# Self-attention maxima placed by a generator that paces VectorE

## The edit

A function `pace` walks through the steps of all groups with a clock in TensorE columns. It has a cost for a VectorE reduction (160 columns and 2.47 for each column), for turns and outs, and for the trip of the shift rows, and places an entry of the stream before a score or value product when a bank is free by that clock; units may belong to a group up to two ahead. Ahead of a group's first scores it places entries until the shift rows have landed by its clock. TensorE, VectorE and ScalarE follow the list of entries, and the three banks are taken in turn. A turn stands after 2 units of the next group in place of 3. The wait for the next block's stacks moves from the first group of a block to the second. The counter `o_turned`, with TensorE's wait for its own turned outputs, is gone; ScalarE waits on `m_ready`.

```diff
@@ -107,9 +107,14 @@
     return views
 
-TURN_LAG = 3
-
-AHEAD = [(10, 10), (14, 14), (18, 18), (24, 24)]
+TURN_LAG = 2
+MAX_BANKS = 3
+
+SCORES_EXTRA, WEIGH_EXTRA = 12, 400
+MAX_START, MAX_COLUMN, MAX_DELAY, NEG_MAX = 160, 2.47, 560, 900
+ENTRY_COLUMNS = {"turn": (P, 1450), "out": (1030, 2300)}
+SHIFT_TRIP, COPY_TRIP = 7600, 1800
 
 def max_units(b):
@@ -121,6 +126,83 @@
         per = per if G % per == 0 else 1
         units += [[(h + n, r, b, keys, n * keys) for n in range(per)] for h in range(0, G, per)]
     return units
+
+def first_col(b, s):
+    return max(0, s - TPB * b) * P
+
+def pace(units, steps, order):
+
+    waiting = []
+    for k, (b, _) in enumerate(order):
+        mine = [("unit", k, n) for n in range(len(units[b]))]
+        if k:
+            mine.insert(TURN_LAG, ("turn", k - 1, 0))
+        waiting += mine
+    waiting.append(("turn", len(order) - 1, 0))
+    entries, due, read, outs = [], {}, [], []
+    landed, negated = {}, {}
+    now = 0
+
+    def out_is_next():
+        return bool(outs) and outs[0][1] <= now
+
+    def may_place(k):
+        return out_is_next() or bool(waiting) and waiting[0][1] <= k + 2
+
+    def earliest():
+        free = read[-MAX_BANKS] if len(read) >= MAX_BANKS else 0
+        if not out_is_next() and waiting[0][0] == "turn":
+            free = max(free, negated[waiting[0][1]])
+        return free
+
+    def place():
+        nonlocal now
+        now = max(now, earliest())
+        what, k, n = ("out", outs.pop(0)[0], 0) if out_is_next() else waiting.pop(0)
+        if what == "unit":
+            columns = sum(product[3] for product in units[order[k][0]][n])
+            took = MAX_START + MAX_COLUMN * columns
+        else:
+            columns, took = ENTRY_COLUMNS[what]
+        now += columns
+        read.append(max([now + MAX_DELAY] + read[-1:]) + took)
+        entries.append((what, k, n))
+        if what == "turn":
+            landed[k] = read[-1] + SHIFT_TRIP
+        elif what == "unit" and n == len(units[order[k][0]]) - 1:
+            negated[k] = read[-1] + NEG_MAX
+
+    def step_of(work, k, columns):
+        nonlocal now
+        while may_place(k) and earliest() <= now:
+            place()
+        due[work] = len(entries)
+        now += columns
+
+    for k, (b, g) in enumerate(order):
+        for s in range(steps[b]):
+            if s == 0:
+                while k not in landed:
+                    place()
+                while may_place(k) and max(now, earliest()) <= landed[k]:
+                    place()
+                now = max(now, landed[k])
+            for h in range(G):
+                step_of(("scores", b, g, s, h), k, BLK - first_col(b, s) + SCORES_EXTRA)
+            if s or k:
+                bb, gg, ss = (b, g, s - 1) if s else (*order[k - 1], steps[order[k - 1][0]] - 1)
+                step_of(("weigh", bb, gg, ss), k, 4 * (BLK - first_col(bb, ss)) + WEIGH_EXTRA)
+            if s == 0 and k:
+                outs.append((k - 1, now + COPY_TRIP))
+    step_of(("weigh", *order[-1], steps[order[-1][0]] - 1), len(order) - 1, 4 * P + WEIGH_EXTRA)
+    outs.append((len(order) - 1, now))
+    while waiting or outs:
+        place()
+    return entries, due
 
 def self_attention(nc, ctx, io, keep, psum):
     def sb(name, shape, dt=F32):
...
@@ -220,55 +301,14 @@
 
     order = [(b, g) for b in range(NB) for g in range(NG)]
-    stream = []
-    for k, (b, _) in enumerate(order):
-        stream += [("unit", k, n) for n in range(len(units[b]))]
-        if k:
-            stream.insert(len(stream) - len(units[b]) + TURN_LAG, ("turn", k - 1, 0))
-    stream.append(("turn", len(order) - 1, 0))
-
-    def cut(k):
-
-        if k + 2 >= len(order):
-            return len(stream)
-        b, g = order[k + 2]
-        return stream.index(("unit", k + 2, 0)) + AHEAD[b][min(g, 1)] + 1
-
-    parts = [stream[:cut(-1)]]
-    for k, (b, g) in enumerate(order):
-        part = stream[cut(k - 1):cut(k)]
-        done = {NG - 2: [k - 2, k - 1] + ([k - 3] if b else []), NG - 1: [k - 1]}.get(g, [])
-        for n, kk in enumerate(sorted(done)):
-            part.insert(len(part) * (n + 2) // (len(done) + 2), ("out", kk, 0))
-        parts.append(part)
-    parts.append([("out", len(order) - 1, 0)])
-    starts = [sum(len(p) for p in parts[:n]) for n in range(len(parts))]
-
-    part_banks = [[1 if n == len(p) - 1 and n % 3 == 0 else n % 3 for n in range(len(p))] for p in parts]
-    bank_of = sum(part_banks, [])
-
-    def since(n, at):
-
-        at += starts[n]
-        return next((d for d in range(1, at + 1) if bank_of[at - d] == bank_of[at]), None)
-
-    def entries_of(b, g):
-
-        k = b * NG + g
-        for at, (what, kk, n) in enumerate(parts[k + 1]):
-            yield what, *order[kk], n, starts[k + 1] + at, since(k + 1, at), m_bank[part_banks[k + 1][at]]
+    entries, due = pace(units, steps, order)
+    at_of = {entry: at for at, entry in enumerate(entries)}
 
     def s_base(b, g):
         return g * steps[b] + NG * sum(steps[:b])
 
     def index(b, g):
         return g + NG * b
-
-    def first_col(b, s):
-        return max(0, s - TPB * b) * P
 
     def following(b, g):
 
@@ -481,8 +521,10 @@
 
             nc.vector.memset(o_bank, 0.0).then_inc(o_cleared, 1)
 
-            def maxima(entries):
-                for what, b, g, n, at, _, bank in entries:
+            def maxima():
+                for at, (what, k, n) in enumerate(entries):
+                    b, g = order[k]
+                    bank = m_bank[at % MAX_BANKS]
 
                     dve.wait_ge(m_ready, at + 1)
                     if what == "unit":
...
@@ -609,7 +648,8 @@
 
                 act.wait_ge(pv_done, s_base(b, g) + steps[b])
                 if b:
-                    act.wait_ge(o_turned, index(b, g) - NG + 1)
+
+                    act.wait_ge(m_ready, at_of["out", index(b, g) - NG, 0] + 1)
                 nc.scalar.activation(out_t[:, g, :], o_bank, ACT.Copy).then_inc(o_copied, 1)
 
             step(0, 0, 0)
@@ -670,11 +710,17 @@
                     if k % 2:
                         last.then_inc(v_ready, 1)
 
-            def maxima(entries):
-                for what, b, g, n, at, since_last, bank in entries:
-                    if since_last is not None:
-
-                        pe.wait_ge(m_read, at + (1 - since_last))
+            issued = 0
+
+            def maxima(upto):
+                nonlocal issued
+                for at in range(issued, upto):
+                    what, k, n = entries[at]
+                    b, g = order[k]
+                    bank = m_bank[at % MAX_BANKS]
+                    if at >= MAX_BANKS:
+
+                        pe.wait_ge(m_read, at - MAX_BANKS + 1)
                     if what == "unit":
                         for h, r, c, keys, col in units[b][n]:
                             out = bank[:, col:col + keys]
@@ -693,9 +739,7 @@
                             last = nc.tensor.transpose(bank[:, r * P:(r + 1) * P], out_t[:, g, r * P:(r + 1) * P],
                                                        ident[:, :])
                         last.then_inc(m_ready, 1)
-
-                        pe.wait_ge(m_ready, at + 1)
-                        pe.sem_inc(o_turned, 1)
+                issued = max(issued, upto)
 
             def scores(b, g, s, h):
                 n = s_base(b, g) + s
@@ -722,29 +766,21 @@
 
             def group(b, g):
 
-                entries = list(entries_of(b, g))
                 pairs = [((b, g), s) for s in range(1, steps[b])]
                 if following(b, g):
                     pairs.append((following(b, g), 0))
-                weights = [BLK - first_col(where[0], s) for where, s in pairs]
-                done = 0
-                for i, (where, s) in enumerate(pairs):
-                    if s == 0:
-                        due = max([done] + [n + 1 for n, e in enumerate(entries) if e[0] == "turn"])
-                        maxima(entries[done:due])
-                        done = due
-
-                        pe.wait_ge(shift_sent, (index(*where) + 1) * 16 * SHIFT_ROWS)
+                for where, s in pairs:
                     for h in range(G):
+                        maxima(due["scores", *where, s, h])
+                        if s == h == 0:
+
+                            pe.wait_ge(shift_sent, (index(*where) + 1) * 16 * SHIFT_ROWS)
                         scores(*where, s, h)
-                        due = len(entries) * (sum(weights[:i]) + weights[i] * (h + 1) / (G + 1)) // sum(weights)
-                        maxima(entries[done:int(due)])
-                        done = max(done, int(due))
-                    weigh(b, g, s - 1 if s else steps[b] - 1)
-                    due = len(entries) * sum(weights[:i + 1]) // sum(weights)
-                    maxima(entries[done:due])
-                    done = max(done, due)
+                    done = s - 1 if s else steps[b] - 1
+                    maxima(due["weigh", b, g, done])
```

(24 more changed lines are left out.)

## The program it belongs to

```python
def _L0_attn_ref(x, wq, w_down, wk_up, wv_up, wo):
    N_HEAD = 16
    PAGE_SIZE = 64
    B, T, E = x.shape
    H = N_HEAD
    D = E // H
    q = (x @ wq).reshape(B, T, H, D)
    lat = x @ w_down
    k = (lat @ wk_up).reshape(B, T, H, D)
    v = (lat @ wv_up).reshape(B, T, H, D)
    cos, sin = _rope_tables(T, D, x.dtype)
    q = _apply_rope(q, cos, sin)
    k = _apply_rope(k, cos, sin)
    scale = 1.0 / jnp.sqrt(jnp.asarray(D, x.dtype))
    scores = jnp.einsum('bqhd,bkhd->bhqk', q, k) * scale
    pages = jnp.arange(T) // PAGE_SIZE
    allowed = pages[None, :] <= pages[:, None]
    scores = jnp.where(allowed[None, None], scores, jnp.finfo(scores.dtype).min)
    attn = jax.nn.softmax(scores, axis=-1)
    out = jnp.einsum('bhqk,bkhd->bqhd', attn, v).reshape(B, T, E)
    return out @ wo
...
x = x + _L0_attn_ref(_layernorm(x, axis=-1), L0_attn_wq, L0_attn_w_down, L0_attn_wk_up, L0_attn_wv_up, L0_attn_wo)
```

## Baseline

| what | value |
|---|---|
| time, median of 3 runs | 806.59 us |
| span of the profiled execution | 803.3 us |
| PE, TensorE matmul, busy | 745.3 us (93%) |
| DVE, VectorE, busy | 619.4 us (77%) |
| ACT, ScalarE, busy | 427.0 us (53%) |
| first scores of self-attention (L707) | 88.87 us |
| last turned output of self-attention (L693) | 530.56 us |
| busy in 80 to 520 us: PE, DVE, ACT | 416.95, 356.39, 291.90 us |

### Profiler output for the unedited kernel

How to read it: one execution, slowest core, us unless ns; L and a number is a source line. 1 busy time by engine, 2 the same in 40 slices (tenths; PEclk the granted TensorE clock), 3 DMA queues, 4 the chain that set the end, 5 groups by cost and what they waited for, 6 DMA issues and landing times. The chain is left out here.

```text
span 803.3 us, 12189 instructions
## 1 busy us (share of the span) xinstructions
PE 745.3 (93%) x4329; PEld 397.5 (49%) x4329; DVE 619.4 (77%) x1107; ACT 427.0 (53%) x879; POOL 150.2 (19%) x171
## 2 busy tenths in 40 slices
PE   8874797999999999999999997989999999999997
PEld 5431232333223333223333332258767999999986
DVE  4899687888998889999888863036754788888886
ACT  1552363676567776656777775951233333333353
POOL 2564000000000000000000000002314455555520
PEclk9986698899999999999999998999999999999999
DMA  7797331020000000000090000030001222222103
GB/s 207 197 284 214 65 106 40 2 67 27 27 2 1 1 2 1 1 1 1 5 301 1 1 1 2 1 112 4 1 1 42 83 82 82 82 82 82 41 1 105
DMA packets 27152, 47.32 MB, mean 59 GB/s; under 512 B 6112, under 2 KB 23008, under 8 KB 26336
## 3 DMA queue, kind: packets, MB, share of 16 engines
q1 hardware_dynamic: 25184, 43.94, 18.3%
q10 hardware_dynamic: 1920, 2.75, 1.2%
HBM read 38.16 MB, written 8.39 MB: 58 GB/s over the span
## 5 line engine op out<-in xcount | busy, mean ns | idle before, releaser
L496 DVE TENSOR_REDUCE part_max<-psum 128x1 f32<-128x512 f32 (+3 forms) x560 | 341.5, 669 | 54.8 <-PE psum L682 49.7
L601 ACT ACTIVATE probs<-psum 128x512 f32<-128x512 f32 (+3 forms) x640 | 293.7, 540 | 155.2 <-PE psum L707 154.2
L682 PE MATMUL psum<-k_stack,q_stack 96*128 96x512 bf16 (+4 forms) x640 | 214.8, 364 | 18.6 <-DVE psum L482 11.3
L707 PE MATMUL psum<-q_stack,k_stack 98*128 98x512 bf16 (+4 forms) x640 | 202.3, 357 | 13.2 <-DMA q_stack<-shift 11.5
L719 PE MATMUL psum<-probs,v_all 128*17 128x512 f32 (+3 forms) x1280 | 149.3, 539 | 0.3
L682 PEld LDWEIGHTS psum<-k_stack,q_stack 96*128 96x128 bf16 (+1 forms) x640 | 60.1, 99 | 171.6 <-DVE part_max L496 121.1
L707 PEld LDWEIGHTS psum<-q_stack,k_stack 98*128 98x128 bf16 (+1 forms) x640 | 60.9, 99 | 94.4 <-ACT probs L601 39.2
L890 POOL MEMSET eps<- 128x4 f32 x1 | 0.1, 102 | 459.2 <-POOLq L283 459.2
L1503 PE MATMUL psum<-ctx_part,qc_part 128*128 128x402 f32 x384 | 77.2, 350 | 1.8 <-PEq L875 1.8
L1579 PE MATMUL psum<-v_parts,p_part 128*128 128x512 f32 (+3 forms) x416 | 77.3, 342 | 0.0
L1503 PEld LDWEIGHTS psum<-ctx_part,qc_part 128*128 128x128 f32 x384 | 69.6, 189 | 3.3 <-issue 2.6
(11 more groups left out here) (146 smaller groups left out, 681.0 us busy)
## 6 DMA issues: line engine op xcount, KB each, us to landing
mask<-in_mask SPq DMA_DIRECT2D x16, 800.5 KB, 4.4
pieces<-k_stack SPq DMA_DIRECT2D x24, 256.0 KB, 4.7
q_stack<-pieces SPq DMA_DIRECT2D x24, 256.0 KB, 4.2
k_stack<-pieces SPq DMA_DIRECT2D x24, 256.0 KB, 4.5
x_sb<-in_x SPq DMA_DIRECT2D x4, 512.0 KB, 8.9
out<-x_sb SPq DMA_DIRECT2D x8, 256.0 KB, 2.2
q_stack<-in_ctxT SPq DMA_DIRECT2D x1, 1601.0 KB, 11.0
probs<-in_cos ACTq DMA_DIRECT2D x4, 256.0 KB
```

Source lines behind the costliest of these rows:

```text
L496: nc.vector.tensor_reduce(part_max[:, h:h + m, r, c:c + 1], src, axis=AX_X, op=ALU.max).then_inc(m_read, 1)
L601: nc.scalar.activation(probs[:, s % 2, h, col:BLK], s_bank[h][:, col:BLK], ACT.Exp, scale=ATTN_SCALE).then_inc(exp_done, 1)
L682: last = nc.tensor.matmul(out, q_stack[b][0:rows, g * G + h, r * P:(r + 1) * P], k_stack[c][0:rows, g * G + h, 0:keys], start=True, stop=True)
L707: nc.tensor.matmul(s_bank[h][:, col:BLK], k_stack[s // TPB][0:rows, g * G + h, (s % TPB) * P:(s % TPB + 1) * P], q_stack[b][0:rows, g * G ...
```

## Timing with the edit

Run time went down by 2.4%.

The kernel after takes 786.37 us (784.44 to 791.69, six runs), against 806.48 us for the kernel before in the same rounds: a ratio of 0.976, with a 95% interval of 0.974 to 0.978. That is 20.1 us less.

A forecast was written before the change was run, and what follows sets the result against it. The prediction took in-order TensorE, held up in self-attention by maxima products whose bank is still being read, as the bound. From 806.6 us it took 18 off (8, 4 and 6) and added 2: near 791 us, range 778 to 804.

The forecast's parts named there:

- Shift waits: Self-attention: of the 11.5 us that scores waited for the shift rows to land, 8 us would go.
- The half speed: Self-attention, 10 us stretch at granted clock 0.50 after a gap: of about 5 us of loss, 4 would go.
- Waits of weight loads: TensorE's maxima weight loads waited 117.8 us for VectorE; perhaps 30 us really lost, of which 6 would go.
- The longer tail: VectorE finishes earlier, so a longer tail runs without maxima, where ScalarE is the limit: 2 us charged against the gain.
- The other side: Large groups: maxima placed too densely block TensorE while ScalarE starves, giving about 819 us; chance of slower 0.10.

## Review

### Why the prediction was right in its time and only partly in its sum

The forecast was 791 us in a range of 778 to 804; 786.4 us was measured.

**The main cause.** TensorE stood still less often ahead of scores. Added up over its steps from one matmul's start to the next, self-attention lost 50.7 us above its usual steps before and 32.3 after, and 13.7 of the 18.4 us between them went ahead of scores: the waits for shift rows, and TensorE's wait for its own transposes. Another 1.9 us went ahead of turned maxima. Taken off the kernel before one at a time, the late maxima of the last group were worth 4.3 us and the wait for transposes 4.4. Making the maxima of the first block 1.3 times sooner gave 4.1 us, in its trace more than half of it by a shorter half-speed stretch. All three together, without the generator, took the kernel before from 806.52 to 791.35 us, 15.2 us.

The last figure explains less of the 20.1 us than it seems, since in its trace 6 to 7 us were time lost at half clock, which the change itself hardly won. The lost clock time says the same, as an estimate: the span times one minus the mean granted clock is about 31 us for the kernel before, 27.5 for the kernel after and 21 with the three edits. What the generator's list and placement add is that the waits do not come back at maxima products: there the time above the usual step was 18.1 us before, about 21 with the three edits, 12.0 in the kernel after, and about 20 in it when its entries were spread evenly, which cost 6.4 us. In the third block, at full clock and without a wait for shift rows in any of them, the kernel before took 136.1 us, the one with three edits 135.5, the kernel after 132.2 and the evenly spread one 133.2. The order of the list, the banks taken in turn, the turn one unit sooner and the moved wait for stacks were not tried apart.

**Shift waits: right, and too small.** The prediction took 8 of 11.5 us; the trace after has 1.3 us of them, so 10.2 went. Together with TensorE's wait of 1.51 us for the last negated maxima they are the gaps ahead of a group's first scores. Moving the last group's maxima sooner, and nothing else, gave 4.3 us. Spreading the entries of the kernel after evenly brought a 2.98 us wait back ahead of the last group and cost 6.4 us.

**The half speed: the wrong stretch.** The prediction took 4 us from the half-speed stretch at 135 to 145 us. This step failed, since the stretch stayed: both traces have 13.7 us at half speed there, from 134 us before and from 127 us after. What went were 6.8 us of half speed behind the last group's wait, at 496 us, and 3.4 us at the start of the next stage. By an estimate, half of the 10.2 us at half speed was lost, about 5 us, so the size was nearly right by another stretch and by luck. In self-attention itself the time above the usual step at half clock fell only from 10.2 to 9.0 us. The Trainium skill (TensorE: Matmul & The Clock Gate, "What's actually happening") says the gate sets the clock by how busy the engine has been recently. The trace agrees at the last group of the kernel before: 5.2 us of waits, then 1.89 us for four scores that take 1.04 at full clock.

**Waits of weight loads: the premise fell.** The prediction put 30 of the 117.8 us that weight loads waited for VectorE down as lost and took 6 back. That wait rose to 133.8 us in the faster kernel, so it does not measure what is lost. Measured from one matmul's start to the next, the time above the usual step ahead of maxima products was 18.1 us before and 12.0 after. That is 6 us less, the size that was forecast, but outputs gave 4.7 back: they wait for a bank more often (1.8 to 6.5 us), since the list places them as soon as they are due. The Trainium skill (Perfetto Trace Analysis, "Tensor Engine Instruction (MATMUL, LD_WEIGHTS)") says that a matmul's end in the profile is estimated rather than observed. The trace agrees: 512-column products are listed at 0.38 us and start 0.22 us apart.

**A part not in the sum.** The prediction left out a small edit of the diff, the removal of TensorE's wait for its own transposes. Removing it alone took 4.4 us off the kernel before. Putting it back into the kernel after cost 7.1 us, 4.5 of them inside self-attention. In the kernel before no row shows it as idle time; it is seen only as 0.42 us in place of 0.11 from the last transpose of an output to the next product.

**The longer tail: not priced.** The prediction charged 2 us for a longer stretch without maxima, in which ScalarE is the limit. VectorE finished its last reduction at 460 us in place of 493, and a step of four scores and their value products takes 1.96 us in that tail in both kernels (four scores every 0.97 us and eight value records in 0.98). From 490 to 500 us of the kernel after ScalarE and TensorE were both busy all the time. No run priced the tail by itself.

**The other side did not come.** The prediction's way to a slower kernel was that maxima placed too densely block TensorE in the large groups. That would have shown there, but the third and fourth blocks up to the last group took 257.8 us after (222.3 to 480.1) and 265.6 before (232.0 to 497.6), 5.2 us of the difference being the two waits.

**The sum.** The forecast took 16 us off and 20.1 went. The terms were 8, 4 and 6 us less and 2 more. That the forecast came this near is partly luck: the half-speed stretch it counted on stayed, the gain ahead of maxima was mostly given back at outputs, and the wait for transposes, which it had at nothing, was worth 4.4 us.

### What to carry to other kernels

When an engine that works in order is nearly full, look first for the few places where it must wait for a chain of small steps (reduce, turn, cut, send), and move the chain's start earlier: here 13.7 of 18.4 us went ahead of scores. Then see that the waits do not come back at the entries that were moved; here that took the finer placement. When a local edit gives the same time as a large change, compare the granted clocks before taking it for the same gain. Ask of every wait of an engine for its own last instruction whether a counter that others already get can take its place: here 15 such waits were 4.4 us of 806. Price a wait by the starts of the instructions around it, not by the idle times of a profile.

### What the runs showed of the hardware

At the end of the first block the granted clock fell to half for a time that differed from kernel to kernel: 13.7 us in the kernels before and after and in that with only the last group's maxima sooner, 10.2 in the kernel after with the wait for transposes put back, 6.8 in the kernel before without that wait and in that with the first block's maxima sooner, 3.4 with the three edits, and none in the kernel after with its entries spread evenly. Each is one trace. In the kernel after and the evenly spread one TensorE was shown busy for about 8.5 of the 10 us up to 135 us. The windows of the evenly spread one (start and end; us; busy us of PE, PEld, DVE, ACT and POOL; granted clock; share and GB/s of DMA):

```profile
125.00:135.00 10.00, 8.46 (x45) 2.57 (x45) 9.69 (x19) 2.90 (x10) 0.00 (x0) 1.00 0.13 34
135.00:145.00 10.00, 10.00 (x69) 3.39 (x68) 9.03 (x17) 8.01 (x16) 0.00 (x0) 1.00 0.20 48
```

The kernel after, with the same list, has a granted clock of 0.59 and 0.73 in these two windows. There TensorE made maxima products alone from 122.8 us on, from 125.6 us one each 0.6 us, as VectorE freed the banks, and the clock fell at 126.8 us. Elsewhere such products start 0.22 us apart, so that the busy share overstates how dense the work was. In order of time:

```profile
126.17 0.39 PE L728 MATMUL psum<-k_stack,q_stack 96*128 96x512 bf16 x1 [0.21 <-DVE part_max L538]
126.76 0.59 PE L728 MATMUL psum<-k_stack,q_stack 96*128 96x512 bf16 x1 [0.21 <-DVE part_max L538]
127.67 0.37 PE L734 MATMUL psum<-ident,neg_max 128*16 128x128 f32 x1 [0.32 <-DVE neg_max L543]
```

It is worth some us: from the first exponential of the second block's first group to that of its second took 23.6 us in the kernel after and 20.9 in the evenly spread one. That the sparse products caused the fall was not tried. The clock also differs between runs of one kernel. The kernel with three local edits took 788.50 and 789.09 us with a mean granted clock of 0.976, and 793.61 and 794.78 us with 0.967 and 0.971. The Trainium skill (TensorE: Matmul & The Clock Gate, "What's actually happening") says that the start of full speed varies from run to run of one kernel. The mean clock of these four runs differed too; their times do not show where.
